# One product of all nodes with each of six type matrices, replaced by nodes sorted by type and seven products of one 128-slot tile

### Which function is being tuned?

```python
x = x + L2_layer(...)
h = jnp.maximum(_layernorm(x, axis=-1), 0.0)
# fourth layer, h is its x
all_h = jnp.einsum('ni,tio->tno', x, W_type)                                   # W_type: 6 x 768 x 768
h = jnp.take_along_axis(all_h, node_types[None, :, None], axis=0)[0]
h = h + b_type[node_types]
m_in = jnp.concatenate([h[row], h[col]], axis=1)                               # 8448 edges
m = jax.nn.relu(m_in @ msg_W1 + msg_b1) @ msg_W2 + msg_b2
...
agg = jax.nn.relu(agg @ agg_W1 + agg_b1) @ agg_W2 + agg_b2
h = h + agg
h = h @ out_W + out_b
```

### Which lines change?

Nodes get a slot each, ordered by type and then by number. A one-hot matrix (nodes by slots) is made in the first layer. It sorts the columns as it turns the rows (`into_slots`). Slots 0 to 127 and 128 to 255 are the two tiles; six sorted types in two tiles meet in at most seven (type, tile) pairs. Each pair is one product of one tile; which tile and which matrix is read from a word that the kernel computed. VectorE adds each product, times a 0/1 column of its slots, to the sorted sums `nat`. A second one-hot product (`of_slots`) brings them back to node order and adds the type bias. The weight pieces of this stage go round five raw buffers instead of three. The sorted rows are stored and gathered in node order for the sum ahead of the last product, where the type bias is added on TensorE. The list of destinations is turned on TensorE and stored in rows instead of being copied by a store of single elements.

```diff
+TYPED = NTYPE + 1
+SPARE = 2
+RING = SPARE + PIECES
...
+        ring = [side(2 * D * q, 2, D).bitcast(F32) for q in range(SPARE)] + [raw[:, i] for i in range(PIECES)]
+        slot_of = side(3072, NT, N).bitcast(F32)
+        node_of = side(3584, NT, N).bitcast(F32)
...
@@ sync engine @@
+            def typed_weights():
+                w = d["weights"].rearrange("(u i k p) f -> (u i) p k f", i=PIECES, k=2, p=P)
+                word = load_type_word(sp)
+                for u in range(TYPED):
+                    back = second_tile(sp, word, u)
+                    for i in range(PIECES):
+                        q = PIECES * u + i
+                        if q >= SPARE:
+                            sp.wait_ge(w_lo, FIRST_TYPED + q - RING + 1)
+                        at = FIRST_TYPED + q - back * PIECES
...
+                        sp.dma_start(ring[q % RING], piece).then_inc(ring_here[q % RING], 16)
...
@@ GpSimd @@
+            wait_taken(pool, "rgat2.pt0")
+            pool.memset(nat[:], 0.0).then_inc(sums_clear, 1)
+            wait_taken(pool, "rgat2.sum0")
...
+            pool.wait_ge(dve_took, taken(f"ty{NTYPE}", 1))
+            pool.dma_start(by_tile(d["h_sorted"]), nat[:]).then_inc(sorted_stored, 16)
...
+                if n == AHEAD - 1:
+                    pool.wait_ge(sorted_stored, 16)
+                    ready(pool, "T.m.h")
+                    for t in range(NT):
+                        of = bass.IndirectOffsetOnAxis(ap=slot_i[:, t:t + 1], axis=0)
+                        pool.indirect_dma_start(nat[:, t], None, d["h_sorted"], of).then_inc(h_back, 16)
...
@@ ScalarE @@
-            act.dma_start(d["slot_dst"][0:NS * P], d["slots"][:, 3:4], allow_slow_non_contiguous=True).then_inc(dst_here, 16)
...
-            for t in range(NTYPE):
-                split_to(unit(f"ty{t}") + 1, 1)
-            take("m.h", nat[:, 0])
+            def pick_tile(u):
+                n = turn("m")
+                if u == 1:
+                    act.wait_ge(t_lo, 3 * n + 3)
+                if u > 2:
+                    act.wait_ge(w_used, PIECES * (unit(f"ty{u - 2}") + 1))
+                at = bass.ds(act.snap(second_tile(act, word, u) * P, min_val=0, max_val=P), P)
+                for cols in (thi, tlo):
+                    act.activation(cols[:, 1 - n % 2, :, (u % 2) * P:(u % 2 + 1) * P], cols[:, n % 2, :, at], ACT.Copy).then_inc(tile_picked, 1)
+            for u in range(TYPED):
+                if 0 < u + 1 < NTYPE:
+                    pick_tile(u + 1)
+                split_to(unit(f"ty{u}") + 1, 1)
             columns("m.h")
+            act.wait_ge(dst_turned, 1)
+            act.activation(dst_rows, ps[0:NS, 4 * (job("T.m.h") % 2) + 3, 0:P], ACT.Copy).then_inc(dst_copied, 1)
+            act.wait_ge(dst_copied, 1)
+            act.dma_start(d["slot_dst"].rearrange("(n p) o -> n (p o)", p=P), dst_rows).then_inc(dst_here, 16)
...
@@ VectorE @@
+            def sort_nodes():
...
+                step(dve.scalar_tensor_tensor(keys, types[:], float(N), iota, ALU.mult, ALU.add))
+                for t in range(NT):
+                    step(dve.scalar_tensor_tensor(found, iota, node_id[:, t:t + 1], keys, ALU.is_equal, ALU.mult, accum_out=sort_key[:, t:t + 1]))
+                for t in range(NT):
+                    step(dve.scalar_tensor_tensor(found, keys, sort_key[:, t:t + 1], ones, ALU.is_lt, ALU.mult, accum_out=slot[:, t:t + 1]))
+                for t in range(NT):
+                    dve.tensor_scalar(slot_of[:, t], iota, slot[:, t:t + 1], None, ALU.is_equal)
...
+            def place_types():
...
+                for c in range(NTYPE - 1):
+                    step(dve.scalar_tensor_tensor(found, types[:], float(c), ones, ALU.is_le, ALU.mult, accum_out=upto[:, c:c + 1]))
...
+                dve.tensor_copy(type_word[:], tile_bits).then_inc(types_sorted, 1)
...
+                    if (L_, k) == ("a", 1):
+                        sort_nodes()
+                    if (L_, k) == ("a", 2):
+                        place_types()
...
             normalise("m", ADDED["m"])
             columns("m")
-            for t in range(NTYPE):
...
-                for i in range(PIECES):
-                    for part, of in ((mhi, thi), (mlo, tlo)):
-                        dve.scalar_tensor_tensor(part[:, t % 2, 2 * i:2 * i + 2], ty, float(t), of[:, n, 2 * i:2 * i + 2],
-                                                 ALU.is_equal, ALU.mult).then_inc(m_here, 1)
-                split_to(unit(f"ty{t}") + 1, 0)
...
+            for u in range(TYPED):
+                split_to(unit(f"ty{u}") + 1, 1)
+                rows_of = typed_rows[:, u:u + 1]
+                if u < NTYPE:
+                    tile = second_tile(dve, word, u)
+                    here = parts[:, tile:tile + 1] if isinstance(tile, int) else parts[:, bass.ds(tile, 1)]
+                    out = rows(job(f"ty{u}"), 0).rearrange("p (o h) c -> p o h c", o=1)
+                    ready(dve, f"ty{u}")
+                    dve.scalar_tensor_tensor(here, out, rows_of, here, ALU.mult, ALU.add).then_inc(dve_took, 1)
...
@@ TensorE @@
+            def into_slots(name):
+                open_job("T." + name)
+                keep_clock("T." + name)
+                for t in range(NT):
+                    pe.wait_ge(rows_here, NT * BY_DVE.index(name) + t + 1)
+                    for k in range(KB):
+                        o = ps[:, 4 * (job("T." + name) % 2) + k // 2, (k % 2) * N:(k % 2 + 1) * N]
+                        ins = pe.matmul(o, tmp[:, t, k * P:(k + 1) * P], slot_of[:, t], start=t == 0 and k % 2 == 0,
+                                        stop=t == NT - 1 and k % 2 == 1, skip_group_check=True)
...
+            def of_slots(name):
+                open_job("T." + name)
+                for t in range(1 + NT):
...
+                        if t == 0:
+                            ins = pe.matmul(o, bias[:, block], tyhot[:], start=k % 2 == 0, stop=False, skip_group_check=True)
+                        else:
+                            ins = pe.matmul(o, nat[:, t - 1, block], node_of[:, t - 1], start=False, stop=t == NT and k % 2 == 1, skip_group_check=True)
...
+            def typed_product(u):
...
+                for i in range(PIECES):
+                    pe.wait_ge(w_lo, PIECES * unit(name) + i + 1)
...
+                        for part in range(2):
+                            for kk in range(2):
+                                for h in range(2):
+                                    ins = matmuls(i, h, part, kk)
+                    ins.then_inc(w_used, 1)
...
+                    for st in range(NT):
+                        for t in range(NT):
+                            o = flat(job("ranks"), 512 + NT * N)[:, 512 + st * N + t * P:512 + st * N + (t + 1) * P]
+                            ins = pe.transpose(o, slot_of[:, t, st * P:(st + 1) * P], ident)
...
-            turn_rows("m")
-            open_job("m.h")
-            add_bias("m.h", lambda t: tyhot[:, t * P:(t + 1) * P])
-            for t in range(NTYPE):
-                def of_type(i, kk, t=t):
-                    if kk == 0:
-                        pe.wait_ge(m_here, 2 * PIECES * t + 2 * i + 2)
-                    return mhi[:, t % 2, 2 * i + kk], mlo[:, t % 2, 2 * i + kk]
-                product(unit(f"ty{t}"), "m.h", of_type, False, t == NTYPE - 1)
-            turn_rows("m.h")
+            into_slots("m")
+            for u in range(TYPED):
+                typed_product(u)
+            of_slots("m.h")
...
-            plain("agg2", "agg1", "agg_b2")
+            open_job("agg2")
+            add_bias("agg2", picked("agg_b2"))
+            for t in range(NT):
+                for h in range(2):
+                    pe.matmul(rows(job("agg2"), t)[:, h, :], tyhot[:, t * P:(t + 1) * P], bias[:, h * HALF:(h + 1) * HALF], start=False, stop=False)
+            product(unit("agg2"), "agg2", turned("agg1"), False, True)
```

More of the change, by code:

```diff
@@ L67 @@
          + ["gat1.0", "gat2.0", "rgat1.0", "rgat1.1", "rgat1.2", "rgat2.0", "rgat2.1", "rgat2.2"]
-         + [f"ty{t}" for t in range(NTYPE)] + ["msgA", "msgB", "msg2", "agg1", "agg2", "out"])
+         + [f"ty{u}" for u in range(TYPED)] + ["msgA", "msgB", "msg2", "agg1", "agg2", "out"])
 def attention_jobs(name, rels, heads):
@@ L87 @@
         + [j for n, (r, h) in ATT.items() for j in attention_jobs(n, r, h)]
-        + ["T.m", "m.h", "T.m.h", "msgA", "msgB", "edges",
+        + ["T.m"] + [f"ty{u}" for u in range(TYPED)] + ["T.m.h", "msgA", "msgB", "edges",
            "T.agg", "msg2", "T.msg2", "agg1", "T.agg1", "agg2", "T.agg2", "out"])
@@ L108, in ends_with @@
         return name + "2"
-    return {"m.h": f"ty{NTYPE - 1}"}.get(name, name if name in UNITS and not name.endswith("root") else None)
+    return name if name in UNITS and not name.endswith("root") else None
 def readers(name):
@@ L115, in readers @@
         return (True, False)
-    if ".sum" in name or name in ("ranks", "countrow", "msg2", "agg2", "out", "a.al", "b.al"):
```

(202 more changed lines are left out.)

6 lines of the change are left out of this document (3 added, 3 removed).

### What did one profiled run look like?

How to read it: one execution, slowest core, us unless ns; L and a number is a source line. 1 busy time by engine, 2 the same in 40 slices (tenths; PEclk the granted TensorE clock), 3 DMA queues, 4 the chain that set the end, 5 groups by cost and what they waited for, 6 DMA issues and landing times.

```text
span 1184.4 us, 16340 instructions
## 1 busy us (share of the span) xinstructions
PE 1058.7 (89%) x5988; PEld 843.0 (71%) x5988; DVE 782.3 (66%) x1096; ACT 544.0 (46%) x542; POOL 189.3 (16%) x183
## 2 busy tenths in 40 slices
PE   5778999999979998999878699999979997999895
PEld 3448997654469976544767497898679995666795
DVE  7997642799954427999675463644176657888455
ACT  2235332788833327888332243733223345555331
POOL 2330000000000000000000187720010015554000
PEclk9999999999998999999999999899989999999998
DMA  6418471645243626453421143024296657888330
GB/s 195 148 29 288 137 230 62 187 116 134 73 153 127 208 73 187 111 133 78 156 101 41 62 153 95 3 95 159 6 46 236 200 192 233 278 280 287 110 107 27
DMA packets 74819, 163.87 MB, mean 138 GB/s; under 512 B 26274, under 2 KB 32240, under 8 KB 74608
## 3 DMA queue, kind: packets, MB, share of 16 engines
q1 hardware_dynamic: 45472, 122.67, 33.8%
q0 software_dynamic: 8912, 33.96, 9.3%
q10 hardware_dynamic: 20368, 6.29, 3.6%
HBM read 151.75 MB, written 8.18 MB: 135 GB/s over the span
## 4 chain that ended last, share of the span: by engine, by line
PE 62%; DVE 27%; issue 3%; ACT 3%; DMA 2%; SPq 1%; POOL 0%; ACTq 0%; DVEq 0%
PE ps L1526 34%; DVE G L1170 12%; PE ps L1889 8%; DVE raw L1170 5%; PE ps L1816 3%; PE ps L1590 3%; PE ps L1663 3%; PE ps L1879 2%; PE ps L1756 2%; PE ps L1558 2%; DVE wlo L1021 1%; PE ps L1580 1%; DMA raw<-in_weights 1%; PE ps L1744 1%; DVE G L1083 1%
## 5 line engine op out<-in xcount | busy, mean ns | idle before, releaser
L1021 DVE TENSOR_TENSOR wlo<-raw,whi 128x1536 fp32r<-128x1536 f32 x108 | 189.4, 1759 | 155.9 <-ACT whi L744 154.7
L744 ACT ACTIVATE whi<-raw 128x1536 fp32r<-128x1536 f32 x108 | 160.4, 1487 | 210.9 <-PE ps L1526 186.0
L1526 PE MATMUL ps<-whi,thi 128*128 128x384 f32 x672 | 174.4, 341 | 15.8 <-DVE tlo L1035 9.0
L1526 PE MATMUL ps<-wlo,thi 128*128 128x384 f32 x672 | 172.9, 338 | 0.0
L1526 PE MATMUL ps<-whi,tlo 128*128 128x384 f32 x672 | 172.7, 338 | 0.0
L1170 DVE TENSOR_TENSOR G<-G 128x1536 f32<-128x1536 f32 x88 | 149.0, 1766 | 0.0
L1526 PEld LDWEIGHTS ps<-whi,thi 128*128 128x128 f32 x672 | 122.2, 191 | 20.3 <-issue 16.8
L864 ACT ACTIVATE G<-ps 128x1536 f32<-128x1536 f32 x88 | 123.0, 1452 | 19.8 <-PE ps L1681 19.8
L1526 PEld LDWEIGHTS ps<-whi,tlo 128*128 128x128 f32 x672 | 123.4, 191 | 0.0
L1526 PEld LDWEIGHTS ps<-wlo,thi 128*128 128x128 f32 x672 | 123.4, 191 | 0.0
L1681 PEld LDWEIGHTS ps<-R 128*128 128x128 f32 x512 | 77.8, 188 | 55.2 <-issue 32.7
(11 more groups left out here) (219 smaller groups left out, 1368.4 us busy)
## 6 DMA issues: line engine op xcount, KB each, us to landing
raw<-in_weights SPq DMA_DIRECT2D x108, 768.0 KB, 4.4
G<-in_L_gnn_query_embs SPq DMA_DIRECT2D x64, 192.0 KB, 5.1
R<-qg_parts SPq DMA_DIRECT2D x32, 192.0 KB, 4.0
R<-hg_parts SPq DMA_DIRECT2D x24, 192.0 KB, 3.1
G<-slot_dst SPq DMA_DIRECT2D x23, 192.0 KB, 4.8
G<-in_edge_attr_T SPq DMA_DIRECT2D x22, 147.0 KB
G<-in_query_T SPq DMA_DIRECT2D x2, 768.0 KB, 5.1
qg_parts<-R ACTq DMA_DIRECT2D x2, 768.0 KB, 6.5
```

The costliest lines, as they stand in the source:

```text
L744: act.activation(whi[:, p % PIECES], raw[:, p % PIECES], ACT.Copy).then_inc(w_hi, 1)
L1021: dve.tensor_tensor(wlo[:, p % PIECES], raw[:, p % PIECES], whi[:, p % PIECES], ALU.subtract).then_inc(w_lo, 1)
L1526: ins = pe.matmul(o[h], lhs[:, t * P:(t + 1) * P], w[:, i, kk, h * HALF:(h + 1) * HALF], start=first, stop=last)
```

### How long did it take before?

| | before |
|---|---|
| median of 3 runs | 1185.08 us (1184.36 to 1188.08) |
| the profiled execution, its own time | 1186.47 us |
| its span | 1184.4 us |
| TensorE matmul busy | 1058.7 us (89%), 5988 instructions |
| TensorE weight load busy | 843.0 us (71%) |
| VectorE busy | 782.3 us (66%) |
| ScalarE busy | 544.0 us (46%) |
| GpSimd busy | 189.3 us (16%) |
| mean granted TensorE clock | 0.975 of full speed |

### What was expected?

TensorE was taken to bound the typed stage, with 432 matmuls filling 76.57 us without a gap. The terms summed as 1185.1 - 25.6 + 6.7, about 1166 us, range 1158 to 1175.

### What happened to the run time?

The kernel now needs 1.5% less time.

The changed kernel took 1165.72 us (median of 4 runs, 1162.59 to 1166.88), the kernel before 1184.72 us beside it (1182.83 to 1188.08): 19.0 us less, a ratio of 0.9845 with a 95% interval of 0.9818 to 0.9871.

A forecast was written before the change was run, and what follows sets the result against it.

The forecast's parts named there:

- The typed products: Typed stage: 252 matmuls instead of 432, 31.9 us less at the same pace; with stalls and stage start 51 us, 25.6 less.
- The three waits: Middle typed units: copies delay the third piece's split, 5.2 us against 4.25, about 1 us lost in three or four units.
- The loads: Typed weight pieces: 2.7 us each at 291 GB/s; thirteen remain, 35 us, hidden.
- Sorting in place of transposing: Start of typed stage: one-hot product 5.2 us against two to three, plus 2 net; masks and part of split wait, minus 2.
- Sorting back: After the last typed product: return to node order adds some 3 us.
- The four small costs: Added on the path: one-hots into node order 1, type bias 0.7, VectorE sorting work 1, extra gathers and stores 1 us.
- The turning of the one-hots: Turning the one-hots into node order adds 1 us on the path.
- The sorting work: First layer: VectorE's sorting work adds 1 us on the path.
- The type bias: In agg2: adding the type bias costs 0.7 us on the path.
- The stores: Extra stores, counted together with extra gathers, add 1 us on the path.
- The gathers: Extra gathers, counted together with extra stores, add 1 us on the path.
- The strongest way to be slower: Typed stage: loads land only every 4.4 us, sixteen pieces take 70, products 77, kernel 1192 us; chance of slower 0.03.

### Why was the prediction right, and where two of its terms were not?

Forecast were 1166 us, and 1165.7 were measured. The main cause of the gain is the one it rested on: TensorE's matmuls bound the typed stage, and there are 252 instead of 432. With every typed matmul made a second time, and all other parts of the change kept, the kernel took 1199.4 us instead of 1165.7, and the typed products ran 87.4 us without a gap instead of 51.7.

Point by point:

- **The typed products, forecast 51 us instead of 76.6.** They took 51.7. The forecast said that not all of 31.9 us would arrive, since ScalarE copies the picked columns ahead of the third piece's split. That held: with the split moved ahead of the copies, TensorE's waits for splits fell from 5.3 to 2.5 us, the stretch from the sort's start to the last typed product from 59.54 to 55.25 us, and the kernel took 1162.9 us. The 7.1 us that the products took beyond 252 times the forecast's 0.177 us are 2.4 us of waiting in the first product, three waits of 1 us in middle ones and 1.6 us of half clock in the second. The three waits were forecast. The first was covered by an allowance of some 3 us for the stage's start, which the forecast did not work out, and the half clock was not foreseen.
- **The loads, forecast as hidden.** Right: with half of the bytes of each typed piece loaded, the stretch stayed at 59.59 us and the kernel at 1165.5. With the reordering as well it stayed at 55.20, against 55.25 with the reordering alone. Fourteen typed pieces, not the forecast's thirteen, were loaded after the stage began. The margin at the end is thin: ScalarE waited twice, 1.2 and 2.2 us, for the first message pieces.
- **Sorting in place of transposing, forecast as no net cost (2 us more for the product, 2 less for masks and waits).** This term was mis-sized: the first typed product came 7.8 us after the turn or sort began instead of 6.1, so the net cost was 1.7 us and not 0. The sort was priced at the full clock, 5.2 us, and set against transposes whose time came from a row at half clock. Both kernels begin this stage after 4.8 us of idle TensorE: the granted clock was 0.50 in the first 1.98 us of the transposes before, and 0.50 in the first 3.08 us of the sort, which took 7.8 us. With 27 more idle matmuls in the idle stretch the sort took 5.45 us, near its price, and the kernel 1161.3; at that clock the first typed product would come some 0.6 us sooner than in the kernel before. The Trainium skill ("TensorE: Matmul & The Clock Gate", Part 1 on the clock gate) says that a gate passes half or all of the pulses by how busy TensorE was recently; the traces agree, 0.50 after the idle stretch in both kernels, 1.00 when it was filled. With the sort left out and plain transposes in its place the kernel took 1158.7 us.
- **Sorting back, forecast 3 us.** From the last typed product to the first columns read, 5.24 us instead of 2.08, so 3.2 more.
- **The four small costs, forecast 3.7 us together** (turning the one-hots into node order 1, the type bias in agg2 0.7, the sorting work on VectorE 1, extra gathers and stores 1). This step failed in the main: about 0.8 us is seen, and 0.7 of it is one wait.
  - The turning of the one-hots: from the second layer's first turned columns to the fourth layer's norm took 268.40 us instead of 268.39, although it lies in it.
  - The sorting work: the first layer's stretch in which it lies took 76.0 us instead of 77.6, with a granted clock of 1.00 instead of 0.98. TensorE was idle for 4.4 us of it in both kernels, while VectorE was busy 44.2 us instead of 36.7. So 7.5 us more work fitted into VectorE's idle time.
  - The type bias: the stretch from agg2's turned columns to the next took 17.55 us instead of 17.46 with the four bias matmuls in it. They fill a wait of 0.4 us that TensorE had there before, and run ahead of the product for the rest.
  - The stores: TensorE has one wait that the kernel before has not, 0.69 us in the second message product. The list of destinations, now stored with the message columns, lands at 931.7 us; the sync engine waits for it, and issues the next load at 932.61 us, 10.9 us after its buffer was free. Six variants of the changed kernel wait there too, 0.34 to 0.71 us. No run moved the store, so this cause is read from the trace alone.
  - The gathers: from the edges' first matmul to the end the changed kernel took 199.4 us, the kernel before 197.7, but with a granted clock of 0.96 instead of 0.97. The kernel with the reordered splits, which has the same work there, took 197.6 at 0.97. So the gathers cost nothing that can be told from the clock.

The forecast of 19 us less was therefore met partly because errors cancelled, which is luck: the small costs were overrated by some 3 us, the sort underrated by 1.7, the products by 0.7 and the sorting back by 0.2. In the two profiled executions the part from the fourth layer's first matmul on fell by 17.2 us, from 315.6 to 298.4, and the medians by 19.0; the 1.8 us between them are inside the spread of the executions.

The strongest way to be slower, loads that land one after the other every 4.4 us, did not come about. A load in the stage took 5.9 to 6.4 us to land, but several were under way, at 306 GB/s.

### What carries over to other kernels?

When a stage stops being bound by one engine, read the order of instructions of its helpers: a small job placed ahead of the next needed one can hold up the engine that waits for it. Here two copies of together 1.6 us cost TensorE 1 us in each of three units, and moving one split ahead of the copies took 4.3 us off the stage, 2.8 of it waits and the rest clock. New work for an engine that has idle time between two waits, as VectorE in the first layer, costs nothing until it delays something; ask for each addition which wait would have to end later, and for a store that moves to a later place, what stands behind it in the queue. And price the first matmuls after an idle stretch at the clock that the rows show there, the old ones and the new ones alike.

### What did the runs show of the hardware?

- TensorE began the fourth layer at half clock in both kernels. After 4.8 us without work its granted clock was 0.50 in the first 1.98 us before the change and in the first 3.08 us after it; with the idle stretch filled with matmuls it was 1.00 throughout the sort.
- The clock can fall a second time. In the changed kernel it was 0.51 for 3.2 us, from 0.6 us after a wait of 2.4 us, about 15 us behind the end of the idle stretch. With half of each load the same wait gave the same, 0.52 for 3.3 us. Where the idle stretch was filled, a wait of 2.4 us was followed by 1.00. Where the idle stretch was there but the wait shorter, 1.4 us without the sort and 0.8 us with the reordered splits, it was 1.00 too. So in these traces, one execution each, it fell again only where both came together. What decides it stays open.
- The end of work that is the same in the changed kernel and in that with the reordered splits, everything ahead of the fourth layer's norm, lay at 861.68 and at 868.66 us in their profiled executions, 7 us apart. The only difference seen is the granted clock: 0.95 to 1.00 in the stretches of the first, 0.94 to 1.00 in those of the second, as 1.00 and 0.96 in a stretch that took 69.9 and 71.8 us. Differences of 3 us between kernels are only to be read from the stage in which they differ.
